# Attention stage: the inverse totals are turned at another place, VectorE inverts between its adds, and TensorE adds the mask of the last 128 keys

### Which function is being tuned?

```python
scores = jnp.einsum('bhqd,bhkd->bhqk', q / math.sqrt(HEAD_DIM), k)
scores = scores + attention_bias
scores = jnp.where(src_mask, -jnp.inf, scores.astype(jnp.float32))
probs = jax.nn.softmax(scores, axis=-1).astype(v.dtype)
ctx = jnp.einsum('bhqk,bhkd->bhqd', probs, v)
```

### What does the change do?

The inverse totals are turned right behind the turns of the block's last unit and ahead of that slot's quarter of the product with V. VectorE takes the reciprocal between its two adds of that slot and no longer at the slot's end. GpSimd adds the mask to the first 1920 columns of a unit only; for the last 128, TensorE accumulates the product of a bf16 identity and the mask tile onto the scores in PSUM. A bf16 copy of the identity is made once at the start.

```diff
--- before.py
+++ after.py
@@ -367,6 +367,7 @@
 
                 dve.wait_ge(eye_ready, 1)
                 pair = lambda ap: ap.rearrange("p (n two) -> p n two", two=2)
+                link(nc.vector.tensor_copy(keep.eye_bf[:], keep.eye[:]))
                 for src, dst in ((g33, g33s), (keep.eye, eye_s)):
                     link(nc.vector.tensor_copy(pair(dst[:])[:, :, 0], pair(src[:])[:, :, 1]))
                     link(nc.vector.tensor_copy(pair(dst[:])[:, :, 1], pair(src[:])[:, :, 0]))
@@ -777,6 +778,7 @@
     GRP = 4
     LAG = 2
     PV_LAG = 6
+    POOLED = 15 * P
     T_BANKS = 3
     AHEAD = 3
     K_AT = (4, 7, 10)
@@ -898,7 +900,7 @@
                     pool.wait_ge(bias_loaded[u], (s // 2) * 16 + 16)
                     if h == 0:
                         pool.wait_ge(m_loaded[r % 2], (s // 2) * 16 + 16)
-                    nc.gpsimd.tensor_tensor(unit[u][:], unit[u][:], mask[r % 2][:], ALU.add).then_inc(unit_masked, 1)
+                    nc.gpsimd.tensor_tensor(unit[u][:, 0:POOLED], unit[u][:, 0:POOLED], mask[r % 2][:, 0:POOLED], ALU.add).then_inc(unit_masked, 1)
 
                 with pool.Fori(0, B * NHG) as g:
                     for r in range(NB):
@@ -913,13 +915,17 @@
                     n = s * HG + h
                     if h == 0:
                         pe.wait_ge(q_loaded[t], (s // 2) * 64 + 64)
+                        pe.wait_ge(m_loaded[t], (s // 2) * 16 + 16)
                     pe.wait_ge(k_loaded[h], g * 64 + 64)
                     for half in range(2):
                         pe.wait_ge(added[half], n + 1)
                         for c in range(2):
                             cols = slice(half * HALF + c * 512, half * HALF + (c + 1) * 512)
                             at = score_ps[half][:, c * 512:(c + 1) * 512]
-                            last = mm(at, qst[t][:, h, :], kst[par][h][:, cols], start=True, stop=True)
+                            by_pe = cols.stop > POOLED
+                            last = mm(at, qst[t][:, h, :], kst[par][h][:, cols], start=True, stop=not by_pe)
+                            if by_pe:
+                                last = mm(at[:, POOLED - cols.start:], keep.eye_bf[:], mask[t][:, POOLED:], start=False, stop=True)
                         last.then_inc(score_ready, 1)
 
                 def bank_for(s, idx):
@@ -961,12 +967,11 @@
 
                     if not end:
                         scores(s0 + j // HG, g, par, (j // HG) % 2, j % HG)
-                    m = j - LAG - HG
-                    if m % HG == 0 and not (begin and m < 0) and not (end and m >= 0):
-                        turn_inverse(s0 + m // HG, (m // HG) % 2)
                     m = j - LAG
                     if not (begin and m < 0) and not (end and m >= 0):
                         turn(s0 + m // HG, (m // HG) % 2, m % HG)
+                        if m % HG == HG - 1:
+                            turn_inverse(s0 + m // HG, (m // HG) % 2)
                     m = j - PV_LAG
                     if not (begin and m < 0) and not (end and m >= 0):
                         weigh(s0 + m // HG, (m // HG) % 2, m % HG)
@@ -1085,8 +1090,12 @@
                     if m % HG == 0 and not (begin and m < 0) and not (end and m >= 0):
                         normalise(s0 + m // HG, (m // HG) % 2)
                     if not end:
-                        for half in range(2):
-                            add(s0 + j // HG, (j // HG) % 2, j % HG, half)
+                        add(s0 + j // HG, (j // HG) % 2, j % HG, 0)
+                    m = j - LAG - HG + 1
+                    if m % HG == 0 and not (begin and m < 0) and not (end and m >= 0):
+                        invert(s0 + m // HG, (m // HG) % 2)
+                    if not end:
+                        add(s0 + j // HG, (j // HG) % 2, j % HG, 1)
                     m = j - LAG
                     mine = []
                     if not (begin and m < 0) and not (end and m >= 0):
@@ -1097,9 +1106,6 @@
                         maximum(s0 + j // HG, (j // HG) % 2, j % HG)
                     for x in mine[1:]:
                         take(s0 + m // HG, (m // HG) % 2, m % HG, x, False)
-                    m = j - LAG - HG + 1
-                    if m % HG == 0 and not (begin and m < 0) and not (end and m >= 0):
-                        invert(s0 + m // HG, (m // HG) % 2)
 
                 for j in range(NU):
                     slot(0, j, True, False)
@@ -1745,6 +1751,7 @@
         scr.wo = k.dram("wo_parts", [2, D, D])
         keep = Names()
         keep.eye = k.sb(outer, "eye", [P, P])
+        keep.eye_bf = k.sb(outer, "eye_bf", [P, P], BF16)
         keep.eps5 = k.sb(outer, "eps5", [P, 1])
         with ExitStack() as front:
             sb = lambda *a: k.sb(front, *a)
```

### What does the profiler show before the change?

The page is one execution under the profiler, slowest core; times in us unless marked ns, Lnnn a source line. Parts: engine busy times, 40 slices in busy tenths (PEclk is TensorE's granted clock), DMA queues, the critical chain, the costliest instruction groups (busy, mean ns, idle before and its releaser), DMA issues. The chain is left out here.

```text
span 4552.7 us, 102091 instructions
## 1 busy us (share of the span) xinstructions
PE 4220.9 (93%) x36474; PEld 3321.9 (73%) x36474; DVE 2765.2 (61%) x5394; ACT 2198.9 (48%) x3131; POOL 2650.4 (58%) x1000
## 2 busy tenths in 40 slices
PE   4687997999999999999999999669999999999997
PEld 1344885888888887888878888557777788787886
DVE  5554334888888888888878888554444433334433
ACT  3322113888888887888878888221111111111111
POOL 2033004999999999999999999550000034126312
PEclk9677998999999999999999999879999999999999
DMA  7445558999999999999999996760001012112100
GB/s 241 139 146 195 217 207 278 334 324 333 329 337 327 332 328 320 327 329 330 335 313 331 323 324 242 234 194 28 28 28 55 28 56 75 33 42 84 63 28 28
DMA packets 336617, 938.67 MB, mean 206 GB/s; under 512 B 43410, under 2 KB 141714, under 8 KB 266836
## 3 DMA queue, kind: packets, MB, share of 16 engines
q1 hardware_dynamic: 326884, 904.50, 58.0%
q0 software_dynamic: 9584, 32.25, 2.3%
HBM read 808.70 MB, written 127.93 MB: 206 GB/s over the span
## 5 line engine op out<-in xcount | busy, mean ns | idle before, releaser
L901 POOL TENSOR_TENSOR unit<-unit,mask 128x2048 f32<-128x2048 f32 x512 | 2085.2, 4121 | 327.4 <-DMA unit<-in_bias 319.1
L1056 DVE CUSTOM_DVE_ANT_0 unit<-score_ps,unit 128x1024 f32<-128x1024 f32 x1024 | 1213.3, 1223 | 384.8 <-PE score_ps L922 261.7
L999 ACT ACTIVATE unit<-unit,neg_max 128x2048 f32<-128x2048 f32 x512 | 1028.0, 2008 | 19.0 <-DVE neg_max L1063 19.0
L937 PE MATMUL turn_ps<-eye,unit 128*128 128x128 f32 x8192 | 1003.0, 276 | 1.2 <-ACT probs_t L1006 0.9
L937 PEld LDWEIGHTS turn_ps<-eye,unit 128*128 128x128 f32 x8192 | 906.7, 141 | 107.3 <-issue 46.6
L1006 ACT COPY probs_t<-turn_ps 128x512 f32<-128x512 f32 x1280 | 720.9, 585 | 276.9 <-PE turn_ps L937 276.9
L1543 PE MATMUL ff_fp<-ff_ht,w 128*128 128x512 f32 x3072 | 769.5, 399 | 36.3 <-DVE ff_ht L1650 17.0
L1555 PE MATMUL ff_acc<-w,ff_hid 128*128 128x512 f32 x3072 | 758.4, 396 | 0.0
L1543 PEld LDWEIGHTS ff_fp<-ff_ht,w 128*128 128x128 f32 x3072 | 577.6, 189 | 182.0 <-issue 24.0
L1555 PEld LDWEIGHTS ff_acc<-w,ff_hid 128*128 128x128 f32 x3072 | 576.9, 188 | 140.1
L922 PE MATMUL score_ps<-k_stack,q_stack 128*128 128x512 f32 x2048 | 619.4, 424 | 47.2 <-DVE part_max L1056 18.0
(11 more groups left out here) (200 smaller groups left out, 3109.6 us busy)
## 6 DMA issues: line engine op xcount, KB each, us to landing
unit<-in_bias SPq DMA_DIRECT2D x512, 1024.0 KB, 8.3
mask<-mask_dram SPq DMA_DIRECT2D x128, 512.0 KB, 6.5
q_stack<-q_dram SPq DMA_DIRECT2D x512, 64.0 KB, 4.2
k_stack<-k_dram SPq DMA_DIRECT2D x128, 256.0 KB, 7.8
mask_dram<-mask_bf SPq DMA_DIRECT2D x32, 512.0 KB, 3.6
x2t<-x2t_dram SPq DMA_DIRECT2D x16, 1024.0 KB, 7.6
q_dram<-qk_parts SPq DMA_DIRECT2D x32, 512.0 KB, 2.8
k_dram<-qk_parts SPq DMA_DIRECT2D x32, 512.0 KB, 2.7
```

The costliest lines, as they stand in the source:

```text
L901: nc.gpsimd.tensor_tensor(unit[u][:], unit[u][:], mask[r % 2][:], ALU.add).then_inc(unit_masked, 1)
L937: last = nc.tensor.transpose(at[:, kk * P:(kk + 1) * P], src[:, keys], keep.eye[:])
L999: nc.scalar.activation(unit[u][:], unit[u][:], ACT.Exp, bias=neg_max[:, u:u + 1], accum_out=total[:, t, h:h + 1]).then_inc(exp_done, 1)
L1056: nc.vector.tensor_tensor_reduce(out=unit[u][:, cols], in0=score_ps[half][:], in1=unit[u][:, cols], scale=1.0, scalar=LOWEST, op0=ALU.add, ...
```

### How fast was the old version?

| | before |
|---|---|
| median of 3 runs | 4554.18 us (4553.17 to 4554.64) |
| profiled execution | 4554.37 us, span 4552.7 us |
| PE busy | 4220.9 us (93%) |
| PE weight loads busy | 3321.9 us (73%) |
| VectorE (DVE) busy | 2765.2 us (61%) |
| ScalarE (ACT) busy | 2198.9 us (48%) |
| GpSimd (POOL) busy | 2650.4 us (58%) |

### What was predicted before the run?

With GpSimd off the path, TensorE bounds the attention stage: 16.17 - 0.53 + 0.4 + 1.5 = 17.5 to 17.6 us a block, +1.3 over 16.29. Over 128 blocks about +170 us gives 4727 us, range 4660 to 4785.

### What happened to the run time?

| | before | after |
|---|---|---|
| median of 5 runs | 4554.64 us (4553.17 to 4556.98) | 4695.99 us (4688.28 to 4706.65) |
| profiled execution | 4554.37 us, span 4552.7 us | 4696.61 us, span 4694.9 us |

A forecast was written before the change was run, and what follows sets the result against it.

The forecast's parts named there:

- GpSimd would drop off the path: Attention stage, mask add: GpSimd falls from 4.08 to an estimated 3.83 us a unit and no longer sets the pace.
- The tie: Attention stage: GpSimd at 16.29 us a block against TensorE's 16.17, so GpSimd sets the pace by about 0.1 us.
- TensorE would stand about 1.1 us for the copy of piece 13: Slot of a block's last turns: TensorE waits about 1.1 us until VectorE empties the bank the inverse needs.
- The term for the inverse: Same slot, after the wait: TensorE turns the inverse totals in about 0.4 us, making +1.5 with the wait.
- The mask matmul was put at 0.1 us: TensorE, each unit's last 128 columns: a bf16 mask matmul with its weight load costs 0.1 us, four a block, +0.4.
- The sum: Attention block: 16.17 - 0.53 + 0.4 + 1.5 = 17.5 to 17.6 us, +1.3 over 16.29.
- The strongest way to the other side: TensorE doesn't wait for piece 13's copy, mask matmul 0.05 or less: block 16.2 us, about 4544 us; faster given 0.05.

### Why was the prediction right in direction and mechanism, and high in two sizes?

The turned tiles of a block leave TensorE in 17 pieces through three PSUM banks in rotation; piece 16, the inverse totals, goes into the bank that piece 13, of the block's last unit, has held. A slot is one turn of TensorE's loop: scores, turns, a quarter of the product with V.

The main cause, outright: by moving the inverse totals in front of the product with V, TensorE comes to them before VectorE has emptied the PSUM bank they need. It stands 1.08 us on average in 127 of 128 blocks, 137.0 us in all, and the kernel takes 141 us longer. With that bank emptied earlier, by ScalarE instead of VectorE, and all of the change in place, the kernel took 4559.15 us against 4559.31 for the kernel before. The change's other effects on TensorE, a cheaper place for the inverse totals (-0.3 us a block) and a mask matmul in each unit (+0.3), about cancel.

- That GpSimd would drop off the path was right: 3.83 us a unit instead of 4.08. That this could gain little rests on rows, since no run relieves GpSimd alone: TensorE was full as well, with 3.91 us a slot and 4.44 with the inverse, 16.17 a block, against GpSimd's 16.29. The tie was even closer than the forecast had it: in every second block one slot takes 4.07 us (2020.29 - 2016.22), so TensorE's slots add up to 16.25 on average. An estimate from these is 0.04 to 0.12 us a block, 5 to 15 us in all.
- That TensorE would stand about 1.1 us for the copy of piece 13 was right: the trace has 1.07, and names VectorE's copy of a turned piece as what ended it. VectorE makes both adds and the reciprocal first, and the adds wait for the scores of the same slot, so in this order its copy cannot be earlier. The Trainium skill, PSUM — Partial Sum Buffer, section "Engine vs sequencer instructions", says that matmuls start and complete in program order; by that rule whatever lies behind a waiting matmul waits too. The trace agrees: the product began at 2027.34, right behind the inverse at 2027.12. With the two exchanged the product ran in that very gap and the kernel took 4590.74 us.
- The term for the inverse was too large, 0.4 us. The slot grew by 5.35 - 3.99 = 1.36 us, of which 1.07 is the wait, so 0.3 is the inverse. With piece 13 copied out early and the wait gone, it was 4.21 - 3.98 = 0.23. Between scores and turns, its old place, it costs 0.53 (4.44 against 3.91) before and 0.52 with the inverse put back.
- The mask matmul was put at 0.1 us, an estimate from a turn of 128 columns (0.12). It takes 3.99 - 3.91 = 0.08, 0.3 a block instead of 0.4, although its own row says 0.23: matmuls overlap, and only the slot's length tells the price. The Trainium skill, TensorE: Matmul & The Clock Gate, section "Back-to-back issue gap", has about 81 ns for a weight load with a matmul of 128 columns in a stream; the trace agrees with 0.08 for this bf16 matmul, while the turns of 128 columns in f32 take 0.12 each.
- The sum, 17.5 to 17.6 us a block, was therefore high: 17.30 in the block shown, 17.35 the median. The forecast time was 4727 us, 31 us above the 4695.99 measured, inside its range. The step that failed is the size of these two terms: 1.5 forecast against 1.36 for wait and inverse together, and 0.4 against 0.3 for the mask, 0.24 us a block or 31 us over 128. That this is just the whole miss is luck, since three other parts about cancel: the sum gives 17.54 - 16.29 = 1.25 us a block, 160 us, and was rounded up to about 173 in the forecast time (+13); outside the attention the changed kernel was 7 us shorter; and a block grew by 149.6/127 = 1.18 us on average and not by the 17.30 - 16.29 = 1.01 of the blocks compared here, mainly because every second block takes 17.55 us, which the sum left out (about 21 us the other way).
- The strongest way to the other side was that TensorE would not wait for that copy and that the mask matmul would cost 0.05 us or less, at 4544 us. The copy was the wait, and the mask matmul cost 0.08. With the wait gone the median block was 16.23 us, about the 16.2 of that other way, and still the kernel was level with before and not 10 us faster. Its blocks alternate between 16.15 and 16.41 us, and with a few longer ones their mean is 16.43, against 16.36 before: the sum of that other way, too, left out the longer slot in every second block.

The parts separate cleanly. With the moves alone and the whole mask on GpSimd the kernel took 4671.35 us (+2.41%); with the mask on TensorE and the inverse put back, 4592.2 us (+0.69%). A mask matmul in each unit moves work onto the engine that is already full: in that last kernel the median block was 16.51 us against 16.29. The reciprocal between the adds was in it too and was not tried alone.

### What carries over to other kernels?

When an in-order engine gets an instruction earlier, look up who last used the buffer it writes and when that user lets go, not only when its inputs are ready: the reciprocal was brought forward in time here, the bank was not. Put what has to wait behind work that is ready, or empty its bank by the engine that gets there first. And where two engines tie, taking work off one can at best gain the small gap between them (0.04 to 0.12 us a block here, by the rows), and giving that work to the other costs its price there (0.3 us a block).

### What was not expected of the hardware?

- A slot's price depends on the neighbours. The same eight instructions of the inverse totals add 0.52 to 0.53 us between scores and turns, but 0.23 between turns and product. Between product and scores they add 4.47 - 3.98 = 0.49, of which about 0.1 is what is left of the wait. What makes the 0.3 us was not tried; it is why the move pays once the bank is free, by about as much (0.3 us a block) as the four mask matmuls cost.
- Every second block, at the head of the two-block loop, TensorE's step from the start of the product to the scores takes 1.17 us instead of 1.01 (2019.12 to 2020.29 before). With the mask on TensorE it takes a median of 1.27 (1.31 in the rows below, 2035.32 to 2036.63), with the moves alone 1.18. About 0.1 us in 64 blocks is some 6 us. Whether the added wait for the mask's load or the longer loop body causes it stays open.

The kernel before, then the changed one:

```profile
2019.12 1.08 PE L956 MATMUL out_ps<-probs_t,v_tile 128*32 128x128 f32 x32
...
2020.29 1.18 PE L922 MATMUL score_ps<-k_stack,q_stack 128*128 128x512 f32 x4
```

```profile
2035.32 1.08 PE L962 MATMUL out_ps<-probs_t,v_tile 128*32 128x128 f32 x32
...
2036.63 1.19 PE L926 MATMUL score_ps<-k_stack,q_stack 128*128 128x512 f32 x4 [0.23 <-issue]
```
